# Two projection banks emptied by ScalarE instead of VectorE, with the values' bias folded into the output projection's bias

**Profiler page.** One profiled execution on the slowest core, in us unless ns is written; L12 is line 12 of the kernel. 1 busy time (PEld: TensorE's weight loads), 2 busy tenths in 40 slices (PEclk: granted clock), 3 DMA queues, 4 the chain that ended last, 5 costly groups with the idle time before them and its releaser, 6 DMA issues.

```text
span 1057.8 us, 24539 instructions
## 1 busy us (share of the span) xinstructions
PE 936.0 (88%) x7774; PEld 679.6 (64%) x7774; DVE 776.4 (73%) x2232; ACT 691.2 (65%) x1680; POOL 571.8 (54%) x1033
## 2 busy tenths in 40 slices
PE   3667999989989999989998999988889899999997
PEld 1445666666666666666665666665547799999675
DVE  3357788988888889887888887886545267865465
ACT  1226677767767767776777776765475577776663
POOL 0444565666676677775677666765365245455000
PEclk7569999999999999998999998999799999999999
DMA  4133233333323332332323332322124133222721
GB/s 89 42 113 105 76 84 98 110 92 87 100 85 113 100 91 83 110 117 82 93 87 100 103 111 84 87 85 80 54 85 147 38 101 102 79 69 60 204 80 40
DMA packets 103750, 96.97 MB, mean 92 GB/s; under 512 B 11205, under 2 KB 95447, under 8 KB 99015
## 3 DMA queue, kind: packets, MB, share of 16 engines
q1 hardware_dynamic: 93687, 83.23, 28.1%
q0 software_dynamic: 4576, 9.42, 2.6%
q10 hardware_dynamic: 5360, 2.75, 1.1%
HBM read 67.78 MB, written 26.71 MB: 89 GB/s over the span
## 4 chain that ended last, share of the span: by engine, by line
PE 56%; DVE 14%; DMA 10%; issue 6%; SPq 5%; ACT 5%; POOL 3%; DVEq 1%; POOLq 0%; ACTq 0%
PE bank L665 10%; PE bank L643 7%; PE bank L632 6%; DVE arena L1254 5%; PE bank L798 5%; PE bank L787 5%; PE bank L620 4%; PE bank L871 4%; PE bank L861 4%; DMA big<-max_parts 3%; PE bank L724 2%; DMA arena<-sorted_tokens 2%; PE bank L681 2%; SPq L498 2%; DMA big<-split_qk 1%
## 5 line engine op out<-in xcount | busy, mean ns | idle before, releaser
L1254 DVE TENSOR_REDUCE arena<-bank 128x2 f32<-128x512 f32 x512 | 349.5, 685 | 104.4 <-PE bank L643 100.5
L938 ACT ACTIVATE arena<-bank 128x512 f32<-128x512 f32 x512 | 303.5, 602 | 150.9 <-PE bank L632 149.7
L643 PE MATMUL bank<-big 72*128 72x256 bf16 x1024 | 203.8, 282 | 16.2 <-DMA big<-max_parts 8.1
L632 PE MATMUL bank<-big 75*128 75x256 bf16 x1024 | 200.3, 278 | 5.6 <-issue 3.9
L643 PEld LDWEIGHTS bank<-big 72*128 72x128 bf16 x1024 | 86.8, 101 | 96.8 <-issue 32.6
L665 PE MATMUL bank<-arena 128*32 128x256 f32 x2048 | 142.8, 398 | 0.5 <-ACT arena L938 0.5
L632 PEld LDWEIGHTS bank<-big 75*128 75x128 bf16 x1024 | 99.1, 99 | 28.0 <-issue 9.6
L1682 POOL DMA_INDIRECT moe_out<-arena x71 | 70.7, 996 | 85.7 <-DVE arena L1430 83.9
L1068 ACT ACTIVATE arena<-bank,arena 128x128 f32<-128x128 f32 x284 | 81.3, 370 | 33.8 <-PE bank L861 33.8
L620 PE MATMUL bank<-ident,arena 128*128 128x128 f32 x448 | 81.0, 288 | 16.3 <-DVE arena L1169 10.4
L665 PEld LDWEIGHTS bank<-arena 128*32 128x32 f32 x2048 | 54.9, 112 | 50.1 <-issue 26.9
(11 more groups left out here) (196 smaller groups left out, 1817.4 us busy)
## 6 DMA issues: line engine op xcount, KB each, us to landing
big<-split_qk SPq DMA_DIRECT2D x192, 192.0 KB
split_qk<-arena SPq DMA_DIRECT2D x64, 192.0 KB, 2.3
arena<-sorted_tokens SPq DMA_DIRECT2D x71, 64.5 KB, 1.9
res<-in_x SPq DMA_DIRECT2D x32, 128.0 KB, 4.6
arena<-mod_rows SPq DMA_DIRECT2D x64, 64.0 KB, 2.9
arena<-mod_rows SPq DMA_DIRECT2D x32, 128.0 KB, 3.0
big<-in_w SPq DMA_DIRECT2D x16, 256.0 KB, 4.7
big<-moe_out SPq DMA_DIRECT2D x8, 512.0 KB, 7.2
```

The lines of the kernel that those rows point to most:

```text
L632: last = pe.matmul(exp_bank[h % 2][:, k * S:(k + 1) * S], k_all[0:ALL_ROWS, buf, h, k * P:(k + 1) * P], q_all[0:ALL_ROWS, buf, h, :], star ...
L643: last = pe.matmul(max_bank[h % 2][:, q * S:(q + 1) * S], q_all[0:QK_ROWS, buf, h, q * P:(q + 1) * P], k_all[0:QK_ROWS, buf, h, :], start= ...
L938: act.activation(probs[:, probs_slot(t, slot), :], exp_bank[slot % 2][:], ACT.Exp, scale=ATT_SCALE).then_inc(exp_done, 1)
L1254: dve.tensor_reduce(neg_max[:, slot // HALF, :, slot % HALF], max_bank[slot % 2][:].rearrange("p (q k) -> p q k", q=TPB), AX.X, ALU.max, n ...
```

**Old kernel.**

| what | value |
|---|---|
| median of 3 runs | 1056.84 us (1053.36 to 1063.17) |
| profiled execution, own time | 1059.58 us |
| its span in the trace | 1057.8 us |
| TensorE busy | 936.0 us (88%) |
| VectorE busy | 776.4 us (73%) |
| ScalarE busy | 691.2 us (65%) |
| GpSimd busy | 571.8 us (54%) |
| granted TensorE clock, mean | 0.949 |
| share of the chain that ended last: TensorE, VectorE, ScalarE | 56%, 14%, 5% |

**Task.**

```python
# linear attention
q = softmax(x @ Wq, axis=-1)
k = softmax(x @ Wk, axis=-2)
v = x @ Wv
ctx = einsum('bnd,bne->bde', k, v) * (1 / sqrt(8))
y = einsum('bnd,bde->bne', q, ctx) / 128
y = y @ Wo + bo
...
# 16-head attention
q, k, v = split(layernorm(x) @ Wqkv + bqkv, 3)
attn = softmax(q @ k.T / sqrt(8))        # each row sums to one
x = x + (attn @ v) @ Wo + bo
```

**Change tried.** The values' bias is no longer added when the values are evicted. It is multiplied once by the output projection's weights on TensorE and added to that projection's bias by VectorE. The values are evicted by a plain copy on ScalarE, in slot 2 in place of slot 1. The projected context matrix is evicted by ScalarE with the inverse sums as scale, and the constant factor moves to the eviction of the context matrix before it.

```diff
@@ -82,6 +82,7 @@
 JOB = {name: n for n, (name, _, _) in enumerate(JOBS)}
 
 STEPS = {
+    "v_out": 2,
     "stats_a": 10, "norm_a": 12, "q_exp": 5, "k_exp": 6, "recips": 8, "stats_b": 0, "norm_b": 3, "stats_c": 6,
     "norm_c": 8, "part0": 15, "part1": 1, "oT_lo": 11, "oT_hi": 0, "h2b": 5, "x3_out": 13, "stats_d": 9, "norm_d": 11,
 }
@@ -200,6 +201,7 @@
         w_log = sb("w_log", [P, NL])
         b_lo = sb("b_lo", [P, D])
         b_v = sb("b_v", [P, D])
+        b_vT = sb("b_vT", [P, 1])
         b_ao = sb("b_ao", [P, D])
         b_log = sb("b_log", [P, NL])
         half_neg = sb("half_neg", [P, TPB])
@@ -327,10 +329,11 @@
 
         (c_loaded, rows_loaded, weights_loaded, shared_loaded, mods_ready, mods_stored, ident_ready, consts_ready,
          half_ready, silu_step, silu_exp, setup_full, setup_taken, mod_step, slots_cleared, slots_stored,
-         ones_ready, ones_row_ready, ids_ready, upper_ready, order_ready) = sems(
+         ones_ready, ones_row_ready, ids_ready, upper_ready, order_ready,
+         bias_full, bias_step) = sems(
              "c_loaded rows_loaded weights_loaded shared_loaded mods_ready mods_stored ident_ready consts_ready "
              "half_ready silu_step silu_exp setup_full setup_taken mod_step slots_cleared slots_stored ones_ready "
-             "ones_row_ready ids_ready upper_ready order_ready")
+             "ones_row_ready ids_ready upper_ready order_ready bias_full bias_step")
 
         (x_loaded, ga_loaded, modb_loaded, gb_loaded, max_full, max_done, exp_full, exp_done, pv_done, q_max_ready,
          k_max_ready, recips, y_scaled, x1_ready, h_scaled, h2_ready, qk_split, split_stored, qk_spread, oT_ready,
@@ -726,6 +729,12 @@
                     close_bank("qk", last)
 
             def spread(t, slot):
+                if t == SPREAD and slot == SLOT["v"]:
+                    pe.transpose(max_bank[0][:, 0:P], b_v[:], ident[:]).then_inc(bias_full, 1)
+                if t == SPREAD and slot == SLOT["v"] + 2:
+                    pe.wait_ge(bias_step, 1)
+                    pe.matmul(max_bank[1][:, 0:D], b_vT[:].to_broadcast([P, P]), w_ao[:], start=True, stop=True
+                              ).then_inc(bias_full, 1)
                 if slot == SLOT["v"]:
                     w = open_bank(t, "v")
                     for n in range(TPB):
@@ -1000,7 +1009,11 @@
                     free(act.activation(qk_T[:].rearrange("p n s -> p (n s)"), bank_of("qk_T")[:], ACT.Copy), "qk_T")
                 if slot == SLOT["lin_ctx"]:
                     full(act, t, "lin_ctx")
-                    free(act.activation(ctx_lin[:], bank_of("lin_ctx")[:, 0:D], ACT.Copy), "lin_ctx")
+                    free(act.activation(ctx_lin[:], bank_of("lin_ctx")[:, 0:D], ACT.Copy, scale=LIN_SCALE), "lin_ctx")
+                if slot == SLOT["lin_m"]:
+                    act.wait_ge(recips, 2 * b + 2)
+                    full(act, t, "lin_m")
+                    free(act.activation(m_lin[:], bank_of("lin_m")[:, 0:D], ACT.Copy, scale=k_rec[:]), "lin_m")
 
             def norm(t, slot):
                 b = t - NORM
@@ -1021,6 +1034,13 @@
                     act.activation(parts[:, :, 0, :], qkf[:], ACT.Copy).then_inc(qk_split, 1)
 
             def spread(t, slot):
+                b = t - SPREAD
+                if slot == SLOT["v_out"]:
+                    full(act, t, "v")
+                    wait(act, pv_done, (b - NBUF + 1) * HEADS)
+                    free(act.activation(
+                        va[:, b % NBUF, :, 0:HEADS * VW].rearrange("p n (h w) -> p n h w", w=VW)[:, :, :, 0:DH],
+                        bank_of("v")[:, 0:TPB * D].rearrange("p (n h d) -> p n h d", n=TPB, d=DH), ACT.Copy), "v")
                 if slot == SLOT["part1"]:
                     act.wait_ge(qk_split, 4 * (t - SPREAD) + 2)
                     act.activation(parts[:, :, 1, :], qkf[:], ACT.Copy).then_inc(qk_split, 1)
@@ -1290,11 +1310,6 @@
                     taken(dve, t, "k")
                     dve.reciprocal(k_rec[:], k_sum[:]).then_inc(recips, 1)
                     dve.reciprocal(q_rec[:], q_sum[:]).then_inc(recips, 1)
-                if slot == SLOT["lin_m"]:
-                    dve.wait_ge(recips, 2 * b + 2)
-                    full(dve, t, "lin_m")
-                    free(dve.tensor_scalar(m_lin[:], bank_of("lin_m")[:, 0:D], k_rec[:], LIN_SCALE, ALU.mult, ALU.mult),
-                         "lin_m")
                 if slot == SLOT["lin_out"]:
                     full(dve, t, "lin_out")
                     for n in range(TPB):
@@ -1317,14 +1332,12 @@
 
             def spread(t, slot, buf):
                 b = t - SPREAD
-                if slot == SLOT["v"]:
-                    full(dve, t, "v")
-                    wait(dve, pv_done, (b - NBUF + 1) * HEADS)
-                    free(dve.tensor_tensor(
-                        va[:, buf, :, 0:HEADS * VW].rearrange("p n (h w) -> p n h w", w=VW)[:, :, :, 0:DH],
-                        bank_of("v")[:, 0:TPB * D].rearrange("p (n h d) -> p n h d", n=TPB, d=DH),
-                        b_v[:].rearrange("p (h d) -> p h d", d=DH).unsqueeze(1).to_broadcast([P, TPB, HEADS, DH]),
-                        ALU.add), "v")
+                if b == 0 and slot == SLOT["v"]:
+                    dve.wait_ge(bias_full, 1)
+                    dve.tensor_copy(b_vT[:], max_bank[0][:, 0:1]).then_inc(bias_step, 1)
+                if b == 0 and slot == SLOT["v"] + 2:
+                    dve.wait_ge(bias_full, 2)
+                    dve.tensor_tensor(b_ao[:], b_ao[:], max_bank[1][:, 0:D], ALU.add).then_inc(bias_step, 1)
 
             def back(t, slot):
                 b = t - BACK
@@ -1651,6 +1664,8 @@
             def back(t, slot):
                 b = t - BACK
                 if slot == SLOT["h2b"]:
+                    if b == 0:
+                        pool.wait_ge(bias_step, 2)
                     wait_apart(pool, res_ready, b)
                     pool.tensor_tensor(h2b[:], batch(keep, b), over(b_ao[:], TPB), ALU.add).then_inc(h2b_ready, 1)
                 if slot == SLOT["stats_d"]:
```

**Effect.** New time over old: 1.0151, so slower.

In ten runs of each, the changed kernel took 1077.81 us in the median (1073.2 to 1082.3) and the kernel before 1062.28 (1053.36 to 1068.77). The ratio is 1.0151, with a 95% interval of 1.0113 to 1.0188: slower by about 15.5 us.

The account below looks back on a forecast made before the run. The prediction took TensorE, busy some 91 of every 100 us, to set the end. Bank wait 17 us plus fold 1 us minus context eviction gain 5 us made 13 us slower; it forecast 1069 us, range 1051 to 1079.

Parts of the forecast that it names:

- a wait of about 0.65 us a turn: Transposed maxima: TensorE waits for the values' bank, freed after ScalarE's third exponential; 19 us over 30 turns, taken as 17.
- the gain at the other eviction: Projected context matrix: ScalarE's eviction ends at 431.79, so TensorE resumes 0.2 us earlier a turn, about 5 us over 27 turns.
- The strongest other way: VectorE, spared 0.77 us a turn, comes early; expert-input stall vanishes, bank wait half hidden; about 1047 us, no separate chance given.
- The fold of the bias: One-time folding of the values' bias into the output projection's bias: adds perhaps 1 us.

**Why the prediction was right in sign and size, and where its terms were off.**

The main cause of the measured slowdown is the values' eviction on ScalarE. It stands behind ScalarE's third exponential and holds a PSUM bank that TensorE needs at once for the transposes of the maxima. TensorE waited 17.9 us for it in 29 turns, in a trace that is 18.0 us longer than that of before; that the two are so near is in part chance, as the waits for transfers differ too. With this eviction alone back on VectorE, everything else of the change kept, the kernel took 1.001 of the time before (0.9971 to 1.005); with the change whole it took 1.0151 (1.0113 to 1.0188). With the eviction on ScalarE but one slot earlier, the wait was gone and about half of the loss with it (1.0079). What is left goes with a second cost, told below.

The prediction, 1069 us or some 12 slower, had this step: a wait of about 0.65 us a turn over 30 turns (19.5 us), cut to 17 us. The trace shows 0.70 us, 17.9 in all. Against the kernel with the values on VectorE the transposes start 0.78 us later; 0.2 us of that comes back at the next transposes, which had waited for VectorE and now need not. A turn is then 0.6 us longer at best: the fastest turn of the steady pipeline, from one start of the linear attention's query and key transposes to the next, is 21.73 us with the change and 21.12 with the values on VectorE. That give-back was not foreseen, so it is in part luck that 17 us fits. Of the 8.8 us by which the measured 1077.81 us lies above the forecast, 5.4 come from the kernel before, which took 1062.28 us in the ten runs and not the 1056.84 us that the forecast started from; the other 3.4 are the change's own.

The term that was mis-sized is the gain at the other eviction. The prediction gave ScalarE's eviction of the projected context matrix 0.27 us, the duration of a copy with a constant scale, and so a gain of 0.2 us a turn, 5 us in all. (It also put that eviction behind ScalarE's twelfth exponential; slot 12 holds the thirteenth, and nothing hangs on it.) With the inverse sums as scale it took 382 ns, not 271. The stall in front of the expert inputs went from 0.75 us to 0.69, not to 0.55: at most 2 us over 27 turns, and nothing in the sum of the whole execution (18.2 us before, 18.6 us after). The Trainium skill, "ScalarE: Activation LUTs", section "What ACT_TABLE_LOAD costs", gives about 93 ns for each per-partition operand in place of a constant; the trace shows 111 ns. With this eviction alone back on VectorE the ratio was 1.0178 (1.0094 to 1.0263, from four runs), not below the change's 1.0151, and this stall came to 20.4 us in 27 waits: little was to be won or lost there.

The strongest other way, that VectorE comes early everywhere and the stalls shrink (about 1047 us), did not happen: VectorE was busy 12.3 us less and waited longer instead, nearly all of it for TensorE, 128.1 us ahead of the row maxima in place of 104.4. The Trainium skill, "Perfetto Trace Analysis", section "Optimizing Scalar/DVE Operations", says that moving work from a saturated VectorE to ScalarE may make sense; in this kernel VectorE was 73% busy, and the move cost 1.5%, because of where the moved work stands in ScalarE's order.

The fold of the bias, put at 1 us, is inside the 1.001 with the values on VectorE and too small to be measured.

What the prediction did not have is a second cost of an extra ScalarE instruction there. With the eviction one slot earlier no wait for the values was left, and the kernel still took 1.0079 (1.0036 to 1.0122). An extra copy on ScalarE at that place, which no one waits for, with the values on VectorE, took 1.0066 (1.0028 to 1.0104). In both traces ScalarE takes the transposed maxima out of the bank later, and TensorE's weight load for the query and value projection, the bank's next user, waits for that: 5.0 us in 27 waits and 5.9 us in 25, against 0.5 us in one wait with the values on VectorE. The fastest turns are 21.29 and 21.33 us in place of 21.12, which makes 5 to 6 us over 30 turns. This agrees with the measured ratios, but it was not undone alone.

So of the 0.61 us by which the change lengthens its fastest turn, some 0.2 us is what one more ScalarE instruction costs there without any wait for the values, and 0.4 us goes with the bank that is emptied late. The times alone do not show this split: the extra copy at the change's own place, with the values on VectorE, took 1.0108 (1.0016 to 1.0201, from four runs), an interval that holds the change's 1.0151 too. The fastest turn in its trace is 21.33 us, and there too TensorE waits at the projection (5.6 us in 23 waits) and not for the values. In the change itself the wait at the projection came to 0.2 us, once: TensorE had already lost the time at the values' bank.

The waits for transfers also differ from trace to trace (13.4 us for query/key rows and maxima before, 17.9 with the change, 14.9 with the eviction one slot earlier, 12.8 with the values on VectorE); with one profile of each kernel it stays open how much of the loss is theirs.

**What to carry to other kernels.**

When an eviction moves to a less busy engine, write down what stands ahead of it in that engine's order and when the bank's next user wants it: here ScalarE, 65% busy, emptied a bank about 0.7 us too late in each turn. An extra instruction delays the evictions behind it as well, so follow the bank to its second next user, and look for that wait at TensorE's weight load too: there stood the 5.0 us, while the projection's matrix products showed no idle time for it. Price a moved operation by a row of the same form: one whose scale is a constant does not price one whose scale is a tile.

**What the runs showed of the hardware that was not expected.**

A copy of 128 x 128 from PSUM on ScalarE took 271 ns with a constant scale and 382 ns with a per-partition scale, longer than VectorE's 341 ns for the same eviction with both factors. The values' eviction took 404 ns on ScalarE and 425 ns with its addition on VectorE (426 ns as a plain copy), nearly the same, so the engines' speeds did not matter for it.
